# One pass over the gate and up weights for both token halves, silu on ACT, and keys and values kept in DRAM by group

**Profile.** The page is one execution under the profiler, slowest core; times in us unless marked ns, Lnnn a source line. Parts: engine busy times, 40 slices in busy tenths (PEclk is TensorE's granted clock), DMA queues, the critical chain, the costliest instruction groups (busy, mean ns, idle before and its releaser), DMA issues.

```text
span 3701.2 us, 50133 instructions; the slowest of 8 cores (3654.2 to 3701.2 us)
## 1 busy us (share of the span) xinstructions
PE 3326.7 (90%) x16064; PEld 1543.7 (42%) x16064; DVE 2158.1 (58%) x3507; ACT 824.8 (22%) x1539; POOL 358.5 (10%) x372
## 2 busy tenths in 40 slices
PE   4879999969899799899798999796999999999998
PEld 2434444434444344344344444343444444444443
DVE  4588777858878788778688788685221221111221
ACT  3400023323323243233233233232000000000000
POOL 0070011101011011011011111010000000000000
PEclk9999999989999999999899999898999999999999
DMA  7226557877766867767777668778536565976662
GB/s 201 63 63 123 90 104 124 126 102 134 130 117 128 117 124 137 156 121 132 96 133 135 123 127 146 106 139 173 189 91 165 125 131 105 247 171 137 137 127 61
DMA packets 485840, 477.43 MB, mean 129 GB/s; under 512 B 368976, under 2 KB 418128, under 8 KB 457040
## 3 DMA queue, kind: packets, MB, share of 16 engines
q0 software_dynamic: 33408, 222.31, 36.9%
q1 hardware_dynamic: 431728, 224.47, 27.2%
q10 hardware_dynamic: 20448, 27.44, 2.2%
HBM read 544.38 MB, written 80.74 MB: 169 GB/s over the span
## 4 chain that ended last, share of the span: by engine, by line
PE 57%; DVE 20%; issue 10%; DMA 6%; ACT 5%; DVEq 1%; POOL 1%; SPq 1%; ACTq 0%; POOLq 0%
PE d_ps L972 24%; PE Y_ps L909 9%; PE jb L883 6%; PE c_ps L964 6%; DMA PT<-E 5%; PE X_ps L909 4%; PE Z_ps L909 4%; ACT E L763 4%; DVE nm L549 3%; DVE ws L489 2%; DVE ws L491 2%; DVE ws L494 2%; DVE rr L652 2%; DVE s L662 2%; PE jb L902 1%
## 5 line engine op out<-in xcount | busy, mean ns | idle before, releaser
L972 PE MATMUL d_ps<-hT,wd 128*128 128x512 bf16 x4096 | 884.2, 379 | 0.0
L972 PEld LDWEIGHTS d_ps<-hT,wd 128*128 128x128 bf16 x4096 | 400.8, 98 | 483.3
L909 PE MATMUL Y_ps<-T,ws 128*128 128x512 f16 x2048 | 485.6, 380 | 122.2 <-DVE s L662 115.9
L695 DVE TENSOR_SCALAR wd<-wd 128x4096 bf16<-128x4096 bf16 x64 | 78.1, 1227 | 556.2 <-DMA wd<-dw 556.2
L763 ACT ACTIVATE E<-sc,nm 128x1024 bf16<-128x1024 f32 (+7 forms) x384 | 329.4, 862 | 296.9 <-DVE nm L553 180.9
L549 DVE TENSOR_REDUCE nm<-sc 128x1 f32<-128x1024 f32 (+7 forms) x384 | 336.8, 904 | 66.8 <-PE sc L925 41.3
L909 PEld LDWEIGHTS Y_ps<-T,ws 128*128 128x128 f16 x2048 | 185.7, 97 | 376.0 <-issue 188.5
L432 POOL TENSOR_TENSOR qq<-qq,s 128x512 f32<-128x512 f32 x128 | 161.1, 1258 | 1476.0 <-DVE qq L640 1476.0
L940 PE MATMUL o_ps<-PT,V 128*128 128x256 bf16 x1088 | 147.7, 283 | 120.9 <-DMA PT<-E 120.8
L909 PE MATMUL X_ps<-B,raw 128*128 128x512 f16 x1024 | 245.3, 383 | 9.2 <-DMA T<-xb_scr 9.2
L909 PE MATMUL X_ps<-XC,raw 128*128 128x512 f16 x1024 | 245.7, 383 | 3.6 <-DVE qst L533 3.6
(11 more groups left out here) (85 smaller groups left out, 3583.2 us busy)
## 6 DMA issues: line engine op xcount, KB each, us to landing
raw<-gw POOLq DMA_DIRECT2D x64, 1024.0 KB, 10.0
raw<-uw POOLq DMA_DIRECT2D x64, 1024.0 KB, 9.0
wd<-dw POOLq DMA_DIRECT2D x64, 1024.0 KB, 10.5
h_scr<-hs SPq DMA_DIRECT2D x256, 128.0 KB, 7.4
hT<-h_scr SPq DMA_DIRECT2D x16, 2048.0 KB, 18.7
xr<-x SPq DMA_DIRECT2D x16, 1024.0 KB, 7.4
xs<-xT SPq DMA_DIRECT2D x32, 512.0 KB, 9.9
out<-oo ACTq DMA_DIRECT2D x64, 256.0 KB, 9.9
```

What stands on the lines that cost most here:

```text
L695: e.tensor_scalar(wd[q % 4][:], wd[q % 4][:], -128.0, None, OP.add).then_inc(S["d_sub"], 1)
L909: i = e.matmul(ps[:], w[:, blk * 1024 + cc * 128:blk * 1024 + cc * 128 + 128], x[:, cc * 512:cc * 512 + 512], start=(first and cc == 0), s ...
L972: return e.matmul(d_ps[b][:], wd[q % 4][:, il * 512 + hl * 128: il * 512 + hl * 128 + 128], hT[:, ic * 1024 + jl * 512:ic * 1024 + jl * 51 ...
```

**Old kernel.**

| What | Value |
|---|---|
| Time, median of 3 runs | 3708.85 us (3702.1 to 4031.49) |
| Profiled execution, its own time | 3702.8 us |
| Its span (slowest core) | 3701.2 us |
| PE busy | 3326.7 us (90%) |
| DVE busy | 2158.1 us (58%) |
| ACT busy | 824.8 us (22%) |
| Stretch 800 to 1200 us: PE, DVE, ACT busy | 362.87, 321.17, 136.31 us of 400 |
| The same stretch: TensorE clock granted, DMA share | 1.00, 0.72 |
| Stretch 2000 to 2400 us: PE, DVE busy; clock; DMA share | 347.43, 301.97 us of 400; 0.97; 0.74 |

**Computes.**

```
Q, K, V = xn Wq^T, xn Wk^T, xn Wv^T     # 16 query heads, 4 key/value heads (groups), head size 128
s = softmax(causal(rope(Q) rope(K)^T / sqrt(128))) V Wp^T
g = silu( (silu(xn Wg^T) * (xn Wu^T)) Wd^T )   # W = (int32 - 128) * scale of the row, 8192 inner features
out = x + s * g
```

**Change tried.** The middle stage visits each weight block once and uses it for both token halves, one step after the other: the order is gate half 0, gate half 1, up half 0, up half 1. So there are 64 loads, 64 shifts and 64 sets of sums in place of 128. `raw` has two buffers in place of three, `ga` eight in place of four, and `PT` one in place of two: a transpose of the next pair is issued only when `pv` of the pair before is done. ACT computes the whole silu of the gate; the DVE operation that finished it goes away. Keys and values are stored to DRAM in the first stage, and each group is loaded at steps 0, 32, 64 and 96; in the last three both units' scores stand at the end of the step. All input differences `T1` to `T4` stay in SBUF, are computed on DVE between query jobs (they were on GpSimd), and `xb_scr` goes away. The orders of the loads around the projection are adapted.

```diff
+def step(n):
+    return n // 4, n // 2, n % 2, n % 4 >= 2
+def early(n):
+    return [] if n in (32, 64, 96) else [2 * n]
+def late(n):
+    return [2 * n, 2 * n + 1] if n in (32, 64, 96) else [2 * n + 1]
...
-    PT = [at(f"PT{r}", 8 + 8 * r, 16 * 256, BF16) for r in range(2)]
+    PT = at("PT", 136, 16 * 256, BF16)
...
     def transpose_p(e, u):
...
-        if p >= 2:
-            e.wait_ge(S["pv_mm"], p - 1)
+        if p >= 1:
+            e.wait_ge(S["pv_mm"], p)
...
     # SP queue, middle stage
+        for n in range(NS):
+            if n % 2 == 0 and n // 2 + 1 < 64:
+                load_qp(e, n // 2 + 1)
+            if n >= 1:
+                if n >= 2 and late(n - 1)[0] != 2 * n - 1:
+                    transpose_p(e, 2 * n - 2)
+                transpose_p(e, 2 * n - 1)
+            if n in (32, 64, 96):
+                load_kt(e, n // 32)
+            if n >= 2:
+                store_y(e, n - 2)
+            if n >= 1 and step(n - 1)[3]:
                 for i in range(4):
+                    store_h(e, n - 1, i)
+            if n in (32, 64, 96):
+                load_v(e, n // 32)
...
+            if early(n):
+                transpose_p(e, 2 * n)
...
     # GpSimd, middle stage
+        for n in range(NS):
+            if n % 2 == 0 and n // 2 + 1 < 64:
...
+                    e.wait_ge(S["p4"], n)
+                load_w(e, n // 2 + 1)
+            e.wait_ge(S["s5"], n + 1)
+            e.wait_ge(S["q"], n + 1)
             e.tensor_tensor(qq[:], qq[:], s5[:], OP.add).then_inc(S["c22"], 1)
...
+    def t_sums(e, i):
+        a = TB[i // 5]
+        if i % 4 == 1:
+            t_sum(e, i, a["T1"], a["B12"], a["B11"])
+            t_sum(e, i + 1, a["T2"], a["B22"], a["T1"])
+        else:
+            t_sum(e, i, a["T3"], a["B22"], a["B12"])
+            t_sum(e, i + 1, a["T4"], a["B21"], a["T2"])
...
     # DVE: two of the four weight sums at a time, every second step
+            if half and more:
+                w_sums(e, mt + 1, True)
...
+            if more:
+                if half:
+                    w_sums(e, mt + 1, False)
+                else:
+                    w_sub(e, mt + 1)
...
-    def gate_part(e, k, i, src):      # DVE
-        e.wait_ge(S["th"], 4 * k + i + 1)
-        e.scalar_tensor_tensor(ga[i][:], ga[i][:], 1.0, src[:], OP.add, OP.mult
-                               ).then_inc(S["ga"], 1)
...
-        e.activation(ga[i][:], src[:], AF.Tanh, scale=gh_c[:, c:c + 1]
-                     ).then_inc(S["th"], 1)
+        e.activation(ga[4 * half + i][:], src[:], AF.Silu, scale=gs_c[:, k:k + 1]
+                     ).then_inc(S["ga"], 1)
...
     # ACT, middle stage
+            e.activation(s1[n % 2][:], X_ps[:], AF.Identity).then_inc(S["s1"], 1)
+            if n >= 1:
+                for u in late(n - 1):
+                    exps(e, u)
...
             e.activation(s5[:], Z_ps[:], AF.Identity).then_inc(S["s5"], 1)
+            for u in early(n):
+                exps(e, u)
+            if not up:
+                e.wait_ge(S["p2"], n + 1)
+                gate_part(e, n, 0, X_ps)
+                e.wait_ge(S["c22"], n + 1)
+                gate_part(e, n, 1, qq)
+                e.wait_ge(S["c12"], n + 1)
+                gate_part(e, n, 2, rr)
+            if n >= 1:
+                y_evict(e, n - 1)
+            if not up:
+                e.wait_ge(S["c21"], n + 1)
+                gate_part(e, n, 3, s1[n % 2])
```

More of the change, by code:

```diff
@@ L33 @@
     + [f"cos_ld{r}" for r in range(4)] + [f"q_st{r}" for r in range(4)]
-    + [f"wq_ld{r}" for r in range(2)] + [f"w_ld{r}" for r in range(3)]
-    + [f"xb_st{r}" for r in range(5)] + [f"xb_ld{r}" for r in range(5)]
+    + [f"k_st{r}" for r in range(4)] + [f"v_st{r}" for r in range(4)]
+    + [f"wq_ld{r}" for r in range(2)] + [f"w_ld{r}" for r in range(2)]
     + [f"qp_ld{r}" for r in range(2)] + [f"y_st{r}" for r in range(2)]
@@ L62 @@
     TWO0.append(TWO0[-1] + (len(chunks(_u)) == 2))
-NM = 2 * 64
+NS = 128
 F16 = mybir.dt.float16
@@ L140, in bank @@
                 nc.psum_tensor(name, [128, (512 if dt == F32 else 1024) * n], dt))
-    KT = at("KT", 96, 4 * T, BF16)
-    V = at("V", 112, NT * 512, BF16)
-    XC = [at(f"XC{c}", (32, 48, 0, 16)[c], 8192, F16) for c in range(4)]
+    XC = [at(f"XC{c}", 16 * c, 8192, F16) for c in range(4)]
     wk = [at(f"wk{r}", 64 + 4 * r, 2048, BF16) for r in range(4)]
     wv = at("wv_t", 80, 8192, BF16)
+    vst = [at(f"vst{r}", 96 + r, 512, BF16) for r in range(4)]
     cos_b = at("cos_b", 128, T, F32)
@@ L168, in build_program @@
[L168 to L173, removed]
-    PT = [at(f"PT{r}", 8 + 8 * r, 16 * 256, BF16) for r in range(2)]
[L175 to L184, removed]
+    TB = [{f"T{i}": at(f"T{i}_{h}", 64 + 32 * h + 8 * (i - 1), 4096, F16)[:]
+           for i in range(1, 5)} for h in range(2)]
+    for h in range(2):
+        TB[h]["B11"], TB[h]["B21"] = halves(2 * h)
+        TB[h]["B12"], TB[h]["B22"] = halves(2 * h + 1)
@@ new lines, in build_program @@
+    raw = [at(f"raw{r}", (160, 16)[r], 4096, F16) for r in range(2)]
+    ws = [at(f"ws{r}", (168, 48)[r], 4096, F16) for r in range(2)]
+    E = [at(f"E{r}", 128 + 4 * r, T, BF16) for r in range(2)]
+    PT = at("PT", 136, 16 * 256, BF16)
+    ga = [at(f"ga{r}", 144 + 2 * r, 512, F32) for r in range(8)]
+    KT = at("KT", 176, T, BF16)
+    V = at("V", 180, NT * 128, BF16)
+    s1 = [at(f"s1_{r}", 184 + 2 * r, 512, F32) for r in range(2)]
+    s5 = at("s5", 188, 512, F32)
+    rr = at("rr", 190, 512, F32)
@@ L185, in build_program @@
+    qq = at("qq", 192, 512, F32)
+    hs = [at(f"hs{r}", 194 + r, 512, BF16) for r in range(4)]
+    qp = [at(f"qp{r}", 198 + r, 512, BF16) for r in range(2)]
+    ys = [at(f"ys{r}", 201 + 0.5 * r, 256, BF16) for r in range(2)]
+    wp = [at(f"wp{r}", (160, 164, 168, 172, 144, 148, 152, 156)[r], 2048, BF16)
           for r in range(8)]
-    sst = [at(f"sst{r}", 200 + r, 512, BF16) for r in range(4)]
-    Y0 = [at(f"Y0_{r}", (40, 56)[r], 4096, BF16) for r in range(2)]
-    YC = [at(f"YC{c}", 136 + 16 * c, 8192, BF16) for c in range(1, 4)]
+    sst = [at(f"sst{r}", 184 + r, 512, BF16) for r in range(4)]
@@ L190, in build_program @@
+    YC = [at(f"YC{c}", (64, 80, 32, 96)[c], 8192, BF16) for c in range(4)]
     hT = at("hT", 0, NIC * 1024, BF16)
@@ L281, in sync_program @@
-        transpose_p(e, 2 * NM - 1)
-        store_y(e, NM - 2)
-        e.wait_ge(S["p4"], NM)
+            if q == 15:
+                for r in range(4):
+                    e.wait_ge(S[f"k_st{r}"], 64)
+                    e.wait_ge(S[f"v_st{r}"], 64)
+                e.wait_ge(S["a_xn"], NT)
+                load_kt(e, 0)
+                load_v(e, 0)
+        load_qp(e, 0)
+        for n in range(NS):
[10 more added lines that the diff above has]
+            if n >= 1 and step(n - 1)[3]:
+                for i in range(4):
+                    store_h(e, n - 1, i)
+            if n in (32, 64, 96):
+                load_v(e, n // 32)
+            if n == 126:
+                e.wait_ge(S["p6"], 127)
+                e.wait_ge(S["p5"], 127)
+                load_yc(e, 0)
+            if n == 127:
+                e.wait_ge(S["p4"], 127)
+                load_yc(e, 1)
+            if early(n):
+                transpose_p(e, 2 * n)
@@ L284, in sync_program @@
+        transpose_p(e, 2 * NS - 1)
+        store_y(e, NS - 2)
+        for i in range(4):
+            store_h(e, NS - 1, i)
+        e.wait_ge(S["p4"], NS)
+        load_yc(e, 2)
+        store_y(e, NS - 1)
+        load_yc(e, 3)
         for r in range(4):
             e.wait_ge(S[f"h_st{r}"], 16 * 64)
[L286 to L291, removed]
+        for ig in (0, 1, 3, 7):
@@ L292, in sync_program @@
             load_hT(e, 0, ig)
         e.wait_ge(S["c_mm"], 52)
-        for ig in (2, 3, 5):
-            load_hT(e, 0, ig)
+        load_hT(e, 0, 4)
+        e.wait_ge(S["c_mm"], 60)
+        load_hT(e, 0, 2)
+        load_hT(e, 0, 5)
         e.wait_ge(S["c_mm"], 64)
+        load_hT(e, 0, 6)
         for r in range(4):
@@ L325, in load_qp, with load_kt, load_v @@
                     ).then_inc(S[f"qp_ld{b % 2}"], 16)
-    def load_xb(e, j, dst):
-        e.wait_ge(S[f"xb_st{j}"], 16)
-        e.dma_start(dst, xb_scr[j]).then_inc(S[f"xb_ld{j}"], 16)
+    def load_kt(e, g):
+        if g:
+            e.wait_ge(S["s_mm"], CH0[64 * g])
+        e.dma_start(KT[:], k_scr[g]).then_inc(S["kt_ld"], 16)
+    def load_v(e, g):
+        if g:
+            e.wait_ge(S["pv_mm"], 32 * g)
+        e.dma_start(V[:], v_scr[g].rearrange("p b d -> p (b d)")).then_inc(S["v_ld"], 16)
     def transpose_p(e, u):
@@ L348, in store_y, with load_yc, store_h @@
                     ).then_inc(S[f"y_st{p % 2}"], 16)
-    def y_done(e, jc):
+    def load_yc(e, jc):
         e.wait_ge(S["y_st0"], 16 * (52 + 4 * jc))
         e.wait_ge(S["y_st1"], 16 * (52 + 4 * jc))
[L355 to L358, removed]
+        e.dma_start(YC[jc][:], y_scr[jc].rearrange("p h t -> p (h t)")
```

(240 more changed lines are left out.)

201 lines of the change are left out of this document (27 added, 174 removed).

**Effect.** New time over old: 0.9355, so faster.

The changed kernel took 3469.72 us (median of 3 runs, 3463.56 to 3611.8) against 3708.85 us; the ratio is 0.9355 with a 95% interval of 0.9304 to 0.9407, about 239 us shorter.

What follows compares the result with a forecast made beforehand. PE was taken to set the middle stage's pace, idle about 240 us, mainly for DVE's recombination and transposes of P. Terms of -85, -8, -45, +20 and +5 were summed to -113 on 3705, or 3590 us, range 3510 to 3700.

Steps and rivals of the forecast that it cites:

- the waits for late recombination on DVE: Middle stage: some 430 us less DVE work shrinks PE's 98.9 us of waits to 10 or 20, about -85 us.
- a third to a half of the 111.8 us of waits for transposes: Middle stage: with half the weight traffic beside the transposes of P, PE's 15 long waits shrink, -45 us.
- 128 table loads of 1.283 us on ACT: Gate steps: silu and exp need different tables, 164 us of loads on ACT, mostly hidden, +20 us.
- the input differences on DVE and the loads of keys and values: Differences fall between query jobs with four banks of slack, key and value loads stand a step ahead: about +5 us.
- the inputs of the second half no longer come back from DRAM: Middle stage: inputs stay in SBUF, so PE's 8.4 us of waits for them go, -8 us.
- The strongest way to the other side: Middle stage: one PT buffer holds PE up 2 us a step, +256 us, about 3890; slower by over 2%: chance 0.12.

**Why the prediction was right in direction and half the size.**

The main cause of the gain is the halved weight traffic of the middle stage, together with the work taken off DVE; neither does it alone. With the bytes of the weight loads halved in the kernel before, and nothing else, it became 2.1% faster; with the same relief of DVE and nothing else, 0.4%, which can't be told from nothing; with both, 5.5%; and the whole change brings 6.45%. The middle stage took 2103.3 us before, 2018.2 with the bytes alone, 2107.3 with the relief of DVE alone, 1916.4 with both and 1903.7 after the change. The other way round, the changed kernel with a second read of one weight block in every second step, so that the old number of bytes flows, lost all that it had gained (0.9989 of the kernel before, with the caveat that its extra copy also writes to DRAM).

- Forecast: the waits for late recombination on DVE shrink from 98.9 us (counted from 700 to 2700 us) to 10 or 20. In part right. Over the whole run they were 115.5 us and are gone, but a wait of 55.6 us for the weight sums stands in their place: the net is 60, not 85. DVE's busy share of the middle stage went from 78% to 68% where about 60% was forecast. With the gate put back on DVE that wait is 106.4 us and the middle stage 51 us longer, so the relief of DVE by the silu on ACT was needed.
- Forecast: a third to a half of the 111.8 us of waits for transposes go, 45 us. This is the term that was mis-sized most. They fell to 6.3 us, by some 105: 86 in the middle stage and 20 in the projection. The step that failed took the wait to shrink at most in proportion to the bytes. The wait came from a tail of late landings: the median landing of a transpose hardly changed (4.2 and 4.1 us), the longest went from 30.0 to 17.9 us, and of those over 15 us there were 11, six of them within 0.2 us of the landing of a weight load, where one is left. With half the bytes and DVE unchanged the waits in the middle stage fell from 92.0 to 9.9 us.
- The terms were added as if they stood by themselves. With less DVE work and the old bytes, the waits for transposes rose from 111.8 to 200.0 us on the core profiled. Two resources took turns at being last in the stage, and the relief of DVE was paid out only once the DMA engines had room. The sum had -85 and -45 as separate gains; the first needed the second.
- Forecast: 128 table loads of 1.283 us on ACT, mostly hidden, +20. The count and the length were right (129 loads, 165.5 us), and no cost shows in PE's waits: those for the exponentials fell from 21.6 to 8.3 us.
- Forecast: the input differences on DVE and the loads of keys and values cost +5. Wrong in sign. The stretch of the query jobs became 29 us shorter. On GpSimd each difference took about 8 us, and beside it DVE's last rope operation, which adds two SBUF operands, was held up: eight of the 64 adds took 5.9 us on average and the other 56 took 692 ns, as all of them do now; on DVE each difference takes 2.29 us. PE's waits for the ropes, 19.4 us, are gone, and its query matmuls take 221 us in place of 231. With the differences back on GpSimd the span was 38 us longer, 33 of it between the first and the last query matmul. The prediction counted what DVE would do more and not what GpSimd's work had cost DVE. The Trainium skill, page "SBUF — State Buffer", section "Who interferes with whom", says that a DVE instruction with two SBUF inputs contends with a GpSimd instruction that reads SBUF, and that one with at most one SBUF input does not, outside DVE's two-port modes. The trace agrees: the rope's operations that read one operand from PSUM took 684 to 693 ns in the mean in either kernel.
- Forecast: the inputs of the second half no longer come back from DRAM, -8. Right: 8.4 us to none.
- Not forecast: 12 us in the projection. Its beginning holds the last `pv`, for which PE waited 19.8 us on a transpose in the kernel before (the other 92.0 us stood in the middle stage); in the changed kernel 0.2 us are left. With the weight bytes halved alone a wait of 17.4 us stayed there, so the gate and up loads are not its cause; the change's new order of the work around the projection was not tested by itself.
- The strongest way to the other side, one `PT` buffer that makes each transpose wait for the `pv` before it, did not come: the SP queue waited 189.9 us for `pv` ahead of transposes, PE only 6.3 us for the transposes themselves. With the old bytes put back, the exponentials waited 374.1 us for transposes, which shows how little room this order has.

How weight loads and transposes share the DMA engines packet by packet was not measured. The Trainium skill, page "DMA: Bandwidth & Descriptors", section "Queues, rings and completion order", says that each engine takes turns between its queues at the boundary of packets. No run here shows the turns themselves; that transposes stretch beside a weight load is seen in the kernel before, where two of them took 20.5 and 21.5 us to land, each within 0.1 us of the landing of a weight load.

**What to carry to other kernels.**

A wait that comes seldom and long, here 15 times up to 24 us where the median transfer landed in 4, is a tail: look at which larger transfers are in flight beside the late ones and what share of the DMA engines the change leaves busy (here 0.53 in place of 0.74), and don't scale the wait by the bytes. Where two resources take turns at being last in a stage, don't add the gains of relieving each; here the one that stayed took back what the other gave. And count work moved off GpSimd as time won on DVE where DVE adds two SBUF operands beside it.

**What had not been expected of the hardware.**

- GpSimd slows one of the weight sums in the changed kernel too. It takes 1131 ns in the mean, against 692 ns in the kernel before, because its new place is in half of the cases beside GpSimd's `qq` add: in the trace those 32 take 1569 ns on average and the other 32 take 693. From the timeline of the changed kernel, one case beside it and one after it:

```profile
1508.58 1.58 POOL L412 TENSOR_TENSOR qq<-qq,s 128x512 f32<-128x512 f32 x1 [11.91 <-DVE qq L625]
...
1509.13 1.57 DVE L521 TENSOR_TENSOR ws<-ws,raw 128x1024 f16<-128x1024 f16 x1
...
1535.31 1.26 POOL L412 TENSOR_TENSOR qq<-qq,s 128x512 f32<-128x512 f32 x1 [12.13 <-DVE qq L625]
...
1537.73 0.69 DVE L521 TENSOR_TENSOR ws<-ws,raw 128x1024 f16<-128x1024 f16 x1
```

- Relief of DVE alone made the DMA waits of the kernel before worse (111.8 to 200.0 us on the core profiled) at the same bytes.
- The mean clock granted to TensorE in the middle stage (1.00 is 2.4 GHz) was lower where PE stood idle for transposes: 0.97 in the kernel before and 0.95 with less DVE work or with the old bytes put back, against 0.99 in the changed kernel and with halved bytes. Right behind the waits of 15.62 and 17.76 us in the kernel before the granted clock was 0.50 (1.2 GHz) for some 2.4 us, in which ten `pv` matmuls took 2.29 us where nine took 1.15 us at 1.00 before the wait. So these waits cost about 1 us more than their own length.
